# One block for two layers: the second layer's streams become turns in the first layer's queues

### What is the reference?

```python
x = L0_attn_x                                   # 8 x 256 x 128
xn = _layernorm(x)
s = _L0_attn_ref(xn, ...)                       # gated slot attention: two scans over 64 slots, 8 heads
g = _silu(_L0_ffn_ref(xn, ...))                 # mixture of 16 experts, top 8, and a shared one
x = x + s * g                                   # x1, what the second layer reads
xn = _layernorm(x)
s = _L1_attn_ref(xn, ...)                       # 4 encoder layers of linear attention with an MLP
g = _silu(_L1_ffn_ref(xn, ...))                 # 2 layers of local attention (window 64, rotary) with an MLP
x = x + s * g
```

### What was edited?

Both layers' engine programs are put into one block, with one string of turns for each engine (the mix of layer 1 is called x there, its fills o, its added positions q, its weight loads w). What layer 1 needed from the block boundary is now told by waits: `slots_over` is the end of the last batch's slot attention, whose buffers were put on a stack of their own, so that layer 1's early tiles lie in them; `layer_over` is the last x1, for the tiles that lie in the rest of layer 0's space. A ring of PSUM banks waits in its first use for the ring that had the bank before. Layer 1's scores take the first two banks, of slot attention. The turns of layer 0 are changed too, and the last experts' turns now stand among layer 1's. To save space, `og_sq` lies in `far` and `l_h2` in `l_s`, with a small memset added in each step of the mix. The diff, without changes of indentation, cut:

```diff
+        elif self.before:
+            owner, bank = self.before[b]
+            owner.wait_all_emptied(pe, bank)
+    def wait_all_emptied(self, eng, bank):
+        eng.wait_ge(self.emptied[bank], len(range(bank, len(self.jobs), len(self.banks))))
...
+    def slots_over(eng):
+        G.wait_filled(eng, (B - 1, "q_t1"))
+        eng.wait_ge(SG["den"], B)
+        eng.wait_ge(SG["v_copied"], B)
+    def layer_over(eng):
+        eng.wait_ge(SR["x1"], B)
+    return Layer(on_sync, on_tensor, on_scalar, on_gpsimd, on_vector), Handover(slots_over, layer_over, G, R, M)
...
-        En = [Banks(ctx, nc, f"enc{i}", psum[2 * i:2 * i + 2], [(n, j) for n in range(LF * NP) for j in e_jobs]) for i in range(LSTEP)]
-        Lo = Banks(ctx, nc, "scores", psum[4:6], [(n, j) for n in range(LF * B) for j in a_jobs])
-        Ff = Banks(ctx, nc, "mix", psum[6:8], mix_jobs)
+    Lo = Banks(ctx, nc, "scores", psum[0:2], [(n, j) for n in range(LF * B) for j in a_jobs], before=[(G, 0), (G, 1)])
+    En = [Banks(ctx, nc, "enc0", psum[2:4], e_all, before=[(G, 2), (R, 0)]),
+          Banks(ctx, nc, "enc1", psum[4:6], e_all, before=[(R, 1), (M, 0)])]
+    Ff = Banks(ctx, nc, "mix", psum[6:8], mix_jobs, before=[(M, 1), (M, 2)])
...
+        def weights():
+            over.slots_over(sync)
                 sync.dma_start(l_wm[0][:], wf["w"][0][:, 3 * INNER:LOC_W]).then_inc(mix_loaded, 16)
+            yield
+            over.layer_over(sync)
                 sync.dma_start(e_w[0][1][:], wa["w"][0][:, 1]).then_inc(enc1_loaded, 16)
+            yield
...
                 def scores():                                   # ScalarE
-                    act.wait_ge(init, 2)
+            over.slots_over(act)
+            act.wait_ge(h_zero, 1)
+            act.wait_ge(ones[0], 1)
...
+                if n == 0:                                      # mix, ScalarE
+                    over.layer_over(act)
...
+        def positions():                                        # VectorE
+            over.slots_over(dve)
+            for p in range(NP):
...
+                if n == 0 and i:                                # the second encoder, VectorE
+                    over.layer_over(dve)
...
+                if n == 0:                                      # mix, VectorE
+                    over.layer_over(dve)
...
+TURNS = {
     "tensor": (
...
+        "ggmggggggmggrmmrmggggggrggrmmmrrgggmmgmgmmgmmgmgmmgmgmmmmgrgmmmgmgmmmmggggggggmmmmrggsmmsssmsmssmrassrmmssmmsm"
+        "mmmrsmmmmsrmsmsmmmmssmmssmmmmmmssmrmramaamsmsmxxsaxxxxsxxabsbxxssxssssxxabxxabssxxxxssxxsxabsaaasabssssxasxxsa"
...
-        layer0(nc, x, x1, w0, tables0, psum, early, tables1, attn1, ffn1)
-        layer1(nc, x1, out, attn1, ffn1, tables1, psum, early)
+        with ExitStack() as long, ExitStack() as slots_only:
+            one, over = layer0(ctx, long, slots_only, nc, x, x1, w0, tables0, psum, early, tables1, attn1, ffn1)
+        two, stored = layer1(ctx, nc, x1, out, attn1, ffn1, tables1, psum, early, over)
+        with nc.Block() as block:
+            @block.tensor
+            def _(pe):
+                turns(TURNS["tensor"], **one.on_tensor(pe), **two.on_tensor(pe))
...
```

More of the change, by code:

```diff
@@ L3 @@
 from concourse import mybir
+from collections import namedtuple
 from contextlib import ExitStack
@@ new lines, in layer0 @@
+    far_sum = sb("far_sum", P, NT, GH, GDK)
+    den, og, og_sq = sb("den", P, 2, NT, D), sb("og", P, NT, D), far[:, 0:NT, :]
+    og_ms, og_rms = sb("og_ms", P, NT * GH), sb("og_rms", P, NT * GH)
+    og_t, attn = sb("og_t", P, T), early.attn
+    score, sel, sel_left = sb("score", P, NT, E), sb("sel", P, NT, E), sb("sel_left", P, NT, E)
+    top8, mix_sum = sb("top8", P, NT, TOPK), sb("mix_sum", P, NT)
+    mix = sb("mix", P, 2, NT, E + 1)
+    tanh_g, hid = sb("tanh_g", P, 2, T), sb("hid", P, 2, T)
@@ new lines, in layer0 @@
+    r_jobs = ["near_v0", "near_v1", "far00", "far01", "far10", "far11", "read", "og_t", "attn"]
+    m_jobs = ["route"]
+    for e in range(E + 1):
+        m_jobs += [f"in{e}"] + ([f"out{e - 1}"] if e else [])
+    m_jobs += [f"out{E}"]
+    G = Banks(ctx, nc, "slots", psum[0:3], [(b, j) for b in range(B) for j in g_jobs])
+    R = Banks(ctx, nc, "read", psum[3:5], [(b, j) for b in range(B) for j in r_jobs])
+    M = Banks(ctx, nc, "moe", psum[5:8], [(b, j) for b in range(B) for j in m_jobs])
@@ L554, in read_out @@
-                            yield
-                        pe.wait_ge(SG["v_copied"], b + 1)
-                        for i in range(2):
-                            R.wait_emptied(pe, (b, f"near_v{i}"))
-                        job = (b, "read")
-                        R.wait_free(pe, job)
-                        for t in range(NT):
-                            for hd in range(GH):
-                                for g in range(2):
-                                    own, at = slice(GRP * g, GRP * (g + 1)), (t * GH + hd) * GDK
-                                    last = pe.matmul(R.tile(job)[own, at:at + GDK], near_w[own, t, hd, :], v_keep[own, p, t, hd * GDK:(hd + 1) * GDK], start=True, stop=True)
@@ new lines, in slot_attention @@
+                                    r, own, hd = (g + swap) % 2, slice(GRP * g, GRP * (g + 1)), 2 * j + i
+                                    last = pe.matmul(got[r][GM * i:GM * (i + 1), t, g], to_mid[own, t, hd * GM:(hd + 1) * GM],
+                                                     kv_chunks[own, t, :, r, hd * GDK:(hd + 1) * GDK], start=True, stop=True)
+                                    if t == NT - 1 and i == 1 and swap:
+                                        G.is_filled(last, (b, f"state{j}{r}"))
+                                    elif t == NT - 1 and i == 1:
+                                        last.then_inc(SG[f"half{r}"], 1)
@@ new lines, in slot_attention @@
+                        yield
+                for j in range(NB):
+                    G.wait_emptied(pe, (b, f"state{j}0"))
+                for g in range(NG):
+                    job = (b, f"state_t{g}")
+                    G.wait_free(pe, job)
+                    for j in range(NB):
+                        last = pe.transpose(G.tile(job)[:, j * P:(j + 1) * P], k_state[:, j, g:GDK * NCH:NG], ident[:])
+                    G.is_filled(last, job)
+                    yield
+                for a in range(2):
+                    G.wait_emptied(pe, (b, f"near{a}"))
+                    for i in range(2):
+                        G.wait_emptied(pe, (b, f"spread{i}{a}"))
@@ new lines, in slot_attention @@
+                for t in range(NT):
+                    job = (b, f"w_t{t}")
+                    G.wait_free(pe, job)
+                    for j in range(NB):
+                        last = pe.transpose(G.tile(job)[:, j * P:(j + 1) * P], to_mid[:, t, j * P:(j + 1) * P], ident[:])
+                    G.is_filled(last, job)
+                    yield
+                for t in range(NT):
+                    job = (b, f"q_t{t}")
+                    G.wait_free(pe, job)
+                    pe.wait_ge(SG["slot_q"], NT * b + t + 1)
+                    for j in range(NB):
+                        last = pe.transpose(G.tile(job)[:, j * P:(j + 1) * P], slots[:, t, j * P:(j + 1) * P], ident[:])
+                    G.is_filled(last, job)
+                    yield
@@ new lines, in read_out @@
+        def read_out():
+            pe.wait_ge(scaled, 1)
+            for b in range(B):
+                p = b % 2
+                for t in range(NT):
+                    G.wait_emptied(pe, (b, f"w_t{t}"))
+                    G.wait_emptied(pe, (b, f"q_t{t}"))
+                for i in range(2):
+                    R.wait_free(pe, (b, f"near_v{i}"))
+                for t in range(NT):
+                    for j in range(NB):
+                        for g in range(2):
+                            for i in range(2):
+                                rows, own = slice(GM * i, GM * (i + 1)), slice(GRP * g, GRP * (g + 1))
+                                at = (t * NB + j) * GRP
+                                last = pe.matmul(R.tile((b, f"near_v{i}"))[own, at:at + GRP], slot_w_t[rows, t, j, own], slot_q_t[rows, t, j, own],
+                                                 start=True, stop=True)
+                                if t == NT - 1 and j == NB - 1 and g == 1:
+                                    R.is_filled(last, (b, f"near_v{i}"))
+                yield
+                for j in range(NB):
+                    G.wait_emptied(pe, (b, f"state{j}1"))
+                for t in range(NT):
+                    for i in range(2):
+                        R.wait_free(pe, (b, f"far{t}{i}"))
+                    for j in range(NB):
+                        for g in range(2):
+                            for i in range(2):
+                                rows, own = slice(GM * i, GM * (i + 1)), slice(GRP * g, GRP * (g + 1))
+                                n = 2 * t + g
```

(263 more changed lines are left out.)

2738 lines of the change are left out of this document (1214 added, 1524 removed).

### What does the profiler show before the change?

The page is one execution under the profiler, slowest core; times in us unless marked ns, Lnnn a source line. Parts: engine busy times, 40 slices in busy tenths (PEclk is TensorE's granted clock), DMA queues, the critical chain, the costliest instruction groups (busy, mean ns, idle before and its releaser), DMA issues.

```text
span 1236.6 us, 27201 instructions
## 1 busy us (share of the span) xinstructions
PE 1083.6 (88%) x10416; PEld 801.8 (65%) x10416; DVE 978.6 (79%) x2240; ACT 649.0 (52%) x1244; POOL 518.4 (42%) x498
## 2 busy tenths in 40 slices
PE   5997999999999899737989898899998979899976
PEld 3776676867787777615666656657674755676764
DVE  2777788878887868768969977878997877878795
ACT  3562656565656473425545456554655545455432
POOL 3230324233332242366445645446565346244532
PEclk8998999999999999868999999999999979999998
DMA  5012001000000000050000000000000000000001
GB/s 175 2 30 87 11 2 23 4 21 7 10 15 11 6 10 2 14 199 10 9 6 9 12 12 10 14 1 14 9 12 13 1 12 11 2 10 13 10 22 44
DMA packets 25566, 27.35 MB, mean 22 GB/s; under 512 B 8496, under 2 KB 20288, under 8 KB 25440
## 3 DMA queue, kind: packets, MB, share of 16 engines
q1 hardware_dynamic: 25008, 24.84, 7.0%
q10 hardware_dynamic: 432, 0.79, 0.2%
HBM read 16.11 MB, written 2.10 MB: 15 GB/s over the span
## 4 chain that ended last, share of the span: by engine, by line
PE 24%; DVE 20%; ACT 4%; issue 4%; DMA 2%; POOL 2%; SPq 0%; DVEq 0%; ACTq 0%; POOLq 0%
PE bank L1307 4%; PE bank L1279 3%; DMA l_s<-l_x 2%; PE bank L1421 2%; DVE l_sq L1754 2%; DVE e_n L1143 2%; PE bank L1271 2%; DVE l_sq L1748 2%; DVE l_qk L1756 1%; PE bank L1429 1%; DVE norm L1744 1%; PE bank L1317 1%; PE bank L1369 1%; DVE sim_max L1774 1%; DVE sim L1780 1%
## 5 line engine op out<-in xcount | busy, mean ns | idle before, releaser
L819 POOL TENSOR_TENSOR y<-y,part 128x256 f32<-128x256 f32 x128 | 94.8, 741 | 245.1 <-ACT part L732 243.5
L1611 POOL TENSOR_TENSOR l_turned<-l_qk,l_rot 128x256 f32<-128x256 f32 x128 | 120.6, 972 | 81.2 <-ACT l_qk L1488 81.2
L732 ACT ACTIVATE part<-bank,mix 128x128 f32<-128x128 f32 x272 | 84.9, 369 | 83.2 <-PE bank L600 79.4
L1615 POOL TENSOR_TENSOR rnorm<-norm,half_pow 128x16 f32<-128x16 f32 x32 | 106.3, 3323 | 6.0 <-DVE norm L1745 5.1
L1307 PE MATMUL bank<-l_w,l_h 128*128 128x512 f32 x192 | 96.8, 633 | 4.8 <-ACT l_h L1482 4.2
L1594 POOL TENSOR_TENSOR e_rstd<-e_var,half_pow 128x4 f32<-128x4 f32 x32 | 36.4, 1136 | 138.4 <-DVE e_var L1139 138.2
L723 ACT ACTIVATE tanh_g<-bank 128x256 f32<-128x256 f32 x136 | 52.8, 389 | 79.0 <-PE bank L592 57.1
L600 PE MATMUL bank<-w_down_t,hid 128*128 128x128 f32 x544 | 89.6, 290 | 2.7 <-DVE hid L1001 2.5
L600 PEld LDWEIGHTS bank<-w_down_t,hid 128*128 128x128 f32 x544 | 76.6, 194 | 20.5 <-issue 12.7
L591 PE MATMUL bank<-xn_t,w_in_t 128*128 128x256 f32 x272 | 87.3, 404 | 0.0
L592 PE MATMUL bank<-xn_t,w_in_t 128*128 128x256 f32 x272 | 82.6, 386 | 0.0
(11 more groups left out here) (263 smaller groups left out, 2924.3 us busy)
## 6 DMA issues: line engine op xcount, KB each, us to landing
l_v<-l_v SPq DMA_DIRECT2D x32, 130.0 KB, 2.4
e_w<-L_attn_w SPq DMA_DIRECT2D x4, 768.0 KB, 6.7
w_in_t<-L_ffn_w_in SPq DMA_DIRECT2D x4, 512.0 KB, 5.6
kv_chunks<-kv SPq DMA_DIRECT2D x128, 16.0 KB
l_wm<-L_ffn_w SPq DMA_DIRECT2D x2, 789.0 KB, 7.3
l_w<-L_ffn_w SPq DMA_DIRECT2D x2, 768.0 KB, 8.3
w_down_t<-L_ffn_w_down SPq DMA_DIRECT2D x4, 256.0 KB, 5.8
e_row<-L_attn_row SPq DMA_DIRECT2D x2, 512.0 KB, 5.1
```

What stands on the lines that cost most here:

```text
L732: last = act.activation(part[:, n % 2, t, :], M.tile(job)[:, t * D:(t + 1) * D], ACT.Copy, scale=mix[:, p, t, e:e + 1])
L819: ins = pool.tensor_tensor(y[:, p], y[:, p], part[:, n % 2], ALU.add)
L1611: last = pool.tensor_tensor(turned[:, t, hs, to], qk[:, t, hs, src], by, ALU.mult)
L1615: pool.tensor_tensor(rnorm[:, t, :], norm2[:, t, :], half_pow[:], ALU.pow).then_inc(SL["rnorm"], 1)
```

### How fast was the old version?

| what | us |
|---|---|
| median of 3 runs (1243.5 to 1252.63) | 1250.0 |
| profiled execution, its own time | 1238.89 |
| its span in the profile | 1236.6 |
| TensorE matmul busy in the span | 1083.6 (88%) |
| VectorE busy | 978.6 (79%) |
| ScalarE busy | 649.0 (52%) |
| GpSimd busy | 518.4 (42%) |

### Faster or slower?

New time over old: 1.0036, so close to no change.

| | before | after |
|---|---|---|
| median, 20 runs each | 1246.44 us (1242.27 to 1252.63) | 1251.85 us (1243.27 to 1258.85) |
| ratio, 95% interval | | 1.0036, 1.002 to 1.0052 |
| profiled execution | 1238.89 us | 1254.48 us |

The kernel did not become faster; it is 0.4% slower. The profiled execution of the kernel before happens to be shorter than all 20 of its timed ones, so the two traces stand 16 us apart and the medians 5 us; the kernels are compared by their medians; the traces say where the time goes, and a size read from them alone can be off by some us.

The account below looks back on a forecast made before the run. TensorE was taken to bound layer 0, and nearly layer 1, running dry between them. The mix following x1 44 us sooner, less x1 10 us later, moves the end about 34 us; 1250 less 35 is 1215 us, range 1197 to 1238.

Parts of the forecast that it names:

- the 44 us that were to be saved between x1 and the mix: Between the layers: the mix follows the last x1 at once rather than 44 us later (569.00 against 525.04).
- That TensorE runs dry between the layers, and that the overlap fills it: From 500 to 560 us: TensorE busy 30.60 us at clock 0.70; scores and first encoder interleave with held-back expert turns.
- The forecast's second count: Between the layers: 25 us idle plus 9 us wasted by the lower clock, 34 us; the prediction's own "first count".
- the hole: TensorE's gap from 500 to 560 us: last read-out, reload of x1 behind the block boundary, ramp to the mix's transposes.
- That the mix follows the last x1 at once: At the start of layer 1's mix: first scores lie ready at the last x1, so no 44 us delay.
- That the rest then takes the time it took: From the mix to the end: the same work remains, so the end moves by about 34 us.
- That the last x1 comes 10 us later: End of layer 0: score matmuls sharing TensorE with experts delay x1 an estimated 10 us, most fitting read-out idle time.
- The way to a slower end that the prediction did name: Overlap and reordered turns after it: mistimed orders lose 34 us of layer 1, plus later x1, giving 1265 us; slower 0.06.
- The sum: Whole kernel: 1250 us less 35 gives 1215 us.

Follow-up runs that it names:

- The joined kernel: Against the changed kernel: still one block with its buffers and banks, but each engine runs the kernel before's layer 0 turns, then layer 1's, without overlap; 1246.52 us, ratio 1.0013.

### Why was the prediction wrong?

The forecast was a kernel 35 us faster, 1215 us; it took 1251.85, 5 us more than before (ratio 1.0036, 1.002 to 1.0052). The main cause of the measured outcome is that the last x1, the output of layer 0 for which layer 1's mix waits, came 63 us later and not 10, which is more than the 44 us that were to be saved between x1 and the mix. 47 of the 63 are the price of the overlap: layer 1's steps stand among the last experts, and x1 needs all the experts, so these steps run ahead of x1. Without the stall they add 26 us of TensorE's time up to x1 (473.73 to 499.35), and its idle time ahead of x1 did not shrink but grew by 22 us (51 to 73). The other 16 are a stall inside layer 0: two set-up steps of layer 1 stand in GpSimd's queue ahead of the read-out of batch 0 and wait for weights that land at 100 to 105 us, so that VectorE waited 16.8 us for GpSimd and TensorE 7.3 us for VectorE. With these two steps moved behind slot attention alone the kernel took 1237.76 us, 14 us less, and was faster than before (0.9923, 0.9893 to 0.9952); a second pair of kernels that differ by this alone took 1255.94 and 1241.50 us. So of the 37 us between forecast and result the stall is 14; the 23 that are left are read from the traces as the later x1. Point by point:

- That TensorE runs dry between the layers, and that the overlap fills it: right in kind, half in size. From 500 us to the start of the mix TensorE's idle time fell from 31 to 15 us (to 14 without the stall), and the clock from 500 to 560 us rose from 0.70 to 0.91. The forecast's second count, 25 us of idle time and 9 us of low clock, took the hole as filled wholly. The Trainium skill, "Perfetto Trace Analysis", section "Optimization Strategy", says that interleaving regimes with different most-contended engines may improve a kernel; these runs agree, once the stall is out: with the set-up late and layer 0's turns mostly as before, 1233.05 us against 1246.52 for one block without overlap, though the two also differ in the order of layer 1's later turns.
- That the mix follows the last x1 at once: right. Its first transposes were done 2 us before x1 was begun, and their eviction started 0.45 us after that, waiting for x1 (1.47 us).
- That the rest then takes the time it took: right within 7 us. From the first eviction of the mix to the end it took 667 us before, 665 after, and 660 to 669 in all five experiments, while that eviction lay anywhere from 570 to 593 us.
- That the last x1 comes 10 us later, since most score matmuls fit into the idle time of the read-out: this step failed. It came 63 us later (588 against 525). With the stall away it still came 47 us later (571.9), and with layer 0's turns mostly as before too (571.3). They did not fit into idle time: the read-out's stretch from the end of slot attention to x1 has 6 us of it in the kernel before (23.60 less 17.37), and ahead of x1 TensorE's idle time rose from 51 us to 73 with the stall away. Held back as they were, the experts left layer 0 barely sooner done: slot attention ended at 497 us, only 4 us earlier than before, and from there to x1 it took 75 us instead of 24, for 144 expert matmuls stand there instead of 48 and some 160 of layer 1 between them. The forecast took the read-out for what x1 waits for. But x1 is x + s * g, and g is what the experts make: before, x1 waited last for the read-out, and in the kernel after for the experts, with the read-out's last matmuls done 8.8 us before the product of the two began. That the overlap moves x1 is shown by a kernel in one block without it, in which x1 came at 532.5 us, 39 us earlier than in the overlapped one with nearly the same turns up to the experts of batch 5 (571.3), with 31 us less of TensorE's time and 7 us less of its idle time ahead of x1; their mixes start together, at 572 us.
- That the change would cost nothing in layer 0: not said, and assumed. The stall is there. The way to a slower end that the prediction did name, an in-order engine standing at a layer 1 turn with layer 0's work behind it, is what happened; it was placed in the overlap and after it, but it struck 400 us earlier, at batch 0, where GpSimd's string has the two set-up turns ("ii"). The slower end was given a chance of 0.06.
- The block boundary: the forecast counted the reload behind it as a part of the hole. Without the boundary but with all turns in the old order the kernel took 1246.52 us (1.0013, 0.9987 to 1.0038), no gain in the medians. In its trace the stretch from x1 to the mix is 5 us shorter; what takes that back is not shown.

The sum also started from 1250 us, the median of three runs; that of 20 is 1246.44. What stays open is whether the new order of layer 0's turns costs anything by itself: 1237.76 us with it and 1233.05 mostly without it have overlapping intervals.

### What carries over to other kernels?

When streams of a later stage are woven into an earlier stage's in-order queues, go through the new letters queue by queue and ask of each what it waits for and what stands behind it: a cheap step that waits for a late load costs what the work behind it loses, here 14 us for four small steps. When work is put ahead of the point that releases the next stage, charge it to that point, less the idle time that is really there; and when work is held back to be mixed with it, look first whether the release needs its result. Filling idle time helps only as far as the release itself does not move back. Where one execution was profiled, see where it lies among the timed ones before its stretches are compared.

### What did the runs show of the hardware?

The granted clock fell at the same step in one kernel and not in another. In the joined kernel layer 0's turns are those of the kernel before, step for step, with the same wait of TensorE for `far` in each batch (1.48 and 1.49 us). The joined kernel first, then the kernel before:

```profile
258.54 2.04 PE L565 MATMUL bank<-v_state,slot_q_t 64*64 64x128 f32 x32 [1.48 <-DVE far L964]
260.51 3.32 PE L429 MATMUL bank<-softplus,tables 128*128 128x512 f32 x4
```

```profile
255.11 2.03 PE L550 MATMUL bank<-v_state,slot_q_t 64*64 64x128 f32 x32 [1.49 <-DVE far L952]
257.07 1.98 PE L414 MATMUL bank<-softplus,tables 128*128 128x512 f32 x4
```

The next four matmuls took 3.32 us in the joined kernel and 1.98 in the kernel before. The mean granted clock was 0.83 from 254 to 264 us in the joined kernel and 1.00 from 250 to 260 in the kernel before, so a part of this stretch ran at the lower of the clock's two levels, 1.2 GHz, in one and all of it at the higher, 2.4 GHz, in the other. In the joined trace such a fall came once in most batches, in the trace of the kernel before once in all of 120 to 500 us. The last x1 of the kernel before starts 8 us earlier (524.6 against 532.5), and its profiled execution lies 7.6 us below the median of its runs; that the falls account for this is likely, but there is no second trace of it that could show it. The Trainium skill, "TensorE: Matmul & The Clock Gate", section "HAM oscillation — how this bites in real kernels", describes a kernel whose clock falls again at each repeated wait for a DMA. The joined trace, with a wait for VectorE, comes near that, with falls in most batches; the kernel before has the same waits almost without the falls, so the repeated wait alone does not decide it.
